# Splitting the row work of an attention stage into single steps, and taking its weighted row sums on VectorE

### What does this kernel compute?

```python
h = _layernorm(x, axis=-1) * (1 + ca) + sa
# _L0_attn_ref(h): window = 16
q = h @ Wq.T + bq; k = h @ Wk.T + bk; v = h @ Wv.T + bv
keep = j >= i - window
att = where(keep, einsum('btc,bsc->bts', q, k) / sqrt(C), NEG_INF)
y = einsum('bts,bsc->btc', softmax(att), v)
x = x + ga * (y @ Wo.T + bo)
```

### Which lines change?

The normalisation of a group is cut into `group_centred` and `group_scaled`, which go into steps of their own; the row sum gets a later step. These, and the statistics, are placed behind the step's remaining low parts and in front of `update`. The row sum becomes four VectorE operations with an accumulated output, in place of GpSimd's product and one VectorE reduction. GpSimd's addition of the value row goes tile by tile. The rows of batch 0 begin at step 24, two and then three to a step, instead of two from step 22. In the prologue the statistics of group 1 and the row sum of group 0 come earlier.

```diff
-        normed_at = [max(turned[p] - 2, -1) for p in range(NGR)]
-        key_part_at = [max(turned[p] - 1, 0) for p in range(NGR)]
-        stats_at = [-1, -1, 1, 3] + [5, 6, 7, 8]
+        stats_at = [-1, -1, 1, 4, 8, 10, 12, 13]
+        centred_at = [-1, -1, 2, 6, 11, 14, 18, 22]
+        scaled_at = [-1, -1, 3, 7, 12, 15, 19, 23]
+        key_part_at = [-1, 2, 5, 9, 14, 17, 21, 25]
...
-        ROWS_AT = 22
+        row_tiles = {24: range(0, 2), 25: range(2, 4), 26: range(4, 6), 27: range(6, 9), 28: range(9, 12), 29: range(12, 16)}
...
-                if p:
-                    pool.wait_ge(s["summed"], p)
-                nc.gpsimd.tensor_tensor(hw[:], hs[:, p % 2], over(wr[:], GT), ALU.mult).then_inc(s["weighed"], 1)
-                nc.gpsimd.tensor_tensor(m.x[:, group, :], m.x[:, group, :], over(m.vrow[:, GROUPS[p][0]], GT), ALU.add).then_inc(s["rowed"], 1)
+                for k in range(GT):
+                    t = tile(p) + k
+                    nc.gpsimd.tensor_tensor(m.x[:, t, :], m.x[:, t, :], m.vrow[:, GROUPS[p][0]], ALU.add).then_inc(s["rowed"], 1)
...
             def key_part(p):
 
                 dst = along[:, tile(p):tile(p) + GT]
-                dve.wait_ge(s["weighed"], p + 1)
+                dve.wait_ge(s["normed"], p + 1)
+                dve.wait_ge(s["raw_done"], 3)
                 dve.wait_ge(s["small_done"], 1)
-                nc.vector.tensor_reduce(dst, hw[:], AX, ALU.add).then_inc(s["summed"], 1)
-                dve.wait_ge(s["summed"], p + 1)
+                if p:
+                    dve.wait_ge(s["along"], p)
+                for k in range(GT):
+                    nc.vector.scalar_tensor_tensor(out=hw[:, k, :], in0=hs[:, p % 2, k, :], scalar=1.0, in1=wr[:], op0=ALU.mult, op1=ALU.mult,
+                                                   accum_out=dst[:, k:k + 1]).then_inc(s["weighed"], 1)
+                dve.wait_ge(s["weighed"], (p + 1) * GT)
                 nc.vector.tensor_scalar(dst, dst, m.kq[:], None, ALU.add).then_inc(s["along"], 1)
...
+            stats(1)
             dve.wait_ge(s["fold_in"], 64)
...
                     if job == ("k", 0, CH - 1):
                         weights_low(0)
-                if n < 0:
-                    key_part(0)
+                        key_part(0)
                 if n + 1 < NT:
                     maxima(n + 1)
                 if tiles_of_step(n - 2):
                     clamp(tiles_of_step(n - 2))
-                for p in range(1, NGR):
-                    if normed_at[p] == n:
-                        normalise(p)
                 for job in probs[EARLY:]:
                     low(job)
+                if n < 0:
+                    group_centred(1)
+                    group_scaled(1)
+                for p in range(2, NGR):
+                    if scaled_at[p] == n:
+                        group_scaled(p)
+                for p in range(1, NGR):
+                    if key_part_at[p] == n:
+                        key_part(p)
+                for p in range(2, NGR):
+                    if centred_at[p] == n:
+                        group_centred(p)
+                    if stats_at[p] == n:
+                        stats(p)
+                if n == GATED_AT + 1:
+                    weights_low(1)
                 for t in tiles_of_step(n):
                     modulate(t)
                 for t in tiles_of_step(n - 2):
                     finish_row(t)
                 if n >= 0:
                     update(n)
-                for p in range(1, NGR):
-                    if key_part_at[p] == n:
-                        key_part(p)
-                    if p >= 2 and stats_at[p] == n:
-                        stats(p)
-                if n == GATED_AT:
-                    weights_low(1)
```

More of the change, by code:

```diff
@@ L193, in attention, with step_of_row @@
         SQUARES_AT, HALF_AT, TURN_AT = 9, 19, 27
-        ROWS_AT = 22
+        row_tiles = {24: range(0, 2), 25: range(2, 4), 26: range(4, 6), 27: range(6, 9), 28: range(9, 12), 29: range(12, 16)}
+        row_steps = sorted(row_tiles)
         def tiles_of_step(n):
-            q = n - ROWS_AT
-            return range(2 * q, 2 * q + 2) if 0 <= q < NTB // 2 else range(0)
+            return row_tiles.get(n, range(0))
+        def step_of_row(t):
+            return next(i for i, n in enumerate(row_steps) if t in row_tiles[n])
         def jobs_of(n):
@@ L311, in _ @@
                 group = slice(tile(p), tile(p) + GT)
-                if normed_at[p] > SQUARES_AT + E - 1 >= normed_at[p - 1]:
+                if scaled_at[p] > SQUARES_AT + E - 1 >= scaled_at[p - 1]:
                     pool.wait_ge(s["clamped"], 1)
                     nc.gpsimd.tensor_tensor(ss[:], ss[:], m.neghalf[:, 0:E], ALU.pow).then_inc(s["se_powed"], 1)
-                if normed_at[p] > HALF_AT >= normed_at[p - 1]:
+                if scaled_at[p] > HALF_AT >= scaled_at[p - 1]:
                     half_gpsimd()
@@ L328, in _ @@
                 pool.wait_ge(s["normed"], p + 1)
-                if p:
-                    pool.wait_ge(s["summed"], p)
-                nc.gpsimd.tensor_tensor(hw[:], hs[:, p % 2], over(wr[:], GT), ALU.mult).then_inc(s["weighed"], 1)
-                nc.gpsimd.tensor_tensor(m.x[:, group, :], m.x[:, group, :], over(m.vrow[:, GROUPS[p][0]], GT), ALU.add).then_inc(s["rowed"], 1)
-            for q in range(NTB // 2):
-                pool.wait_ge(s["row_clamped"], q + 1)
-                nc.gpsimd.tensor_tensor(ssx[:, 2 * q:2 * q + 2], ssx[:, 2 * q:2 * q + 2], m.neghalf[:, 0:2], ALU.pow).then_inc(s["row_powed"], 1)
+                for k in range(GT):
+                    t = tile(p) + k
+                    nc.gpsimd.tensor_tensor(m.x[:, t, :], m.x[:, t, :], m.vrow[:, GROUPS[p][0]], ALU.add).then_inc(s["rowed"], 1)
+            for i, n in enumerate(row_steps):
+                some = slice(row_tiles[n][0], row_tiles[n][-1] + 1)
+                pool.wait_ge(s["row_clamped"], i + 1)
+                nc.gpsimd.tensor_tensor(ssx[:, some], ssx[:, some], m.neghalf[:, some], ALU.pow).then_inc(s["row_powed"], 1)
         @block.tensor
@@ L519, in high @@
                     if p == 0 and o == 0:
-                        act.wait_ge(s["weighed"], NGR)
+                        act.wait_ge(s["along"], NGR)
                         act.wait_ge(s["t_ready"], at["k", NGR - 1, CH - 1] + 1)
@@ L584, in _, with group_centred @@
         def _(dve):
-            def normalise(p):
+            def group_centred(p):
                 b, t0 = GROUPS[p][0], tile(p)
@@ L592, in normalise @@
                     dve.wait_ge(s["t_ready"], at["k", p - 2, CH - 1] + 1)
-                    dve.wait_ge(s["weighed"], p - 1)
+                    dve.wait_ge(s["along"], p - 1)
                 for k in range(GT):
@@ L597, in normalise, with group_scaled @@
                                                    op0=ALU.subtract, op1=ALU.mult).then_inc(s["centred"], 1)
+            def group_scaled(p):
+                b, t0 = GROUPS[p][0], tile(p)
                 for k in range(GT):
@@ L675, in update @@
                 dve.wait_ge(s["rden_done"], n + 1)
-                dve.wait_ge(s["rowed"], own_q(n)[0] + 1)
+                dve.wait_ge(s["rowed"], (own_q(n)[0] + 1) * GT)
                 dve.wait_ge(s["pv_done"], probs_to[n + 1])
@@ L740, in finish_row @@
             def finish_row(t):
-                dve.wait_ge(s["row_powed"], t // 2 + 1)
+                dve.wait_ge(s["row_powed"], step_of_row(t) + 1)
                 dve.wait_ge(s["gx_done"], 1)
@@ L755, in _ @@
                     if job == ("m", 0, 0):
-                        normalise(0)
+                        group_centred(0)
+                        group_scaled(0)
                     if job == ("m", 1, 0):
                         output_weights()
-                        stats(1)
                     if job == ("k", 0, CH - 1):
                         weights_low(0)
-                if n < 0:
-                    key_part(0)
+                        key_part(0)
                 if n + 1 < NT:
```

### What did one profiled run look like?

The page is one execution under the profiler, slowest core; times in us unless marked ns, Lnnn a source line. Parts: engine busy times, 40 slices in busy tenths (PEclk is TensorE's granted clock), DMA queues, the critical chain, the costliest instruction groups (busy, mean ns, idle before and its releaser), DMA issues. The chain is left out here.

```text
span 1830.0 us, 24948 instructions
## 1 busy us (share of the span) xinstructions
PE 1679.6 (92%) x9107; PEld 1368.3 (75%) x9107; DVE 1196.3 (65%) x2574; ACT 713.6 (39%) x1411; POOL 566.9 (31%) x436
## 2 busy tenths in 40 slices
PE   6889989999999999979964999999979999999996
PEld 4678877888866888857753888888746666898986
DVE  5776578764434656535666898999967634667673
ACT  2223333434323234424124566666511212445452
POOL 3211021000000003311351666666500021677764
PEclk8899999999999999989986999999989999999999
DMA  6000000010010000101016122122120013565553
GB/s 213 4 1 1 1 1 1 1 47 1 1 46 1 1 13 18 58 12 52 24 35 235 53 64 73 61 76 62 52 85 24 23 48 117 123 169 148 146 127 35
DMA packets 72913, 102.91 MB, mean 56 GB/s; under 512 B 14668, under 2 KB 53720, under 8 KB 72536
## 3 DMA queue, kind: packets, MB, share of 16 engines
q1 hardware_dynamic: 58840, 82.81, 13.7%
q0 software_dynamic: 12288, 17.31, 5.2%
q10 hardware_dynamic: 1664, 1.18, 0.2%
HBM read 77.19 MB, written 23.47 MB: 55 GB/s over the span
## 5 line engine op out<-in xcount | busy, mean ns | idle before, releaser
L1678 POOL DMA_INDIRECT k_xe<-rows_dram,idx x64 | 83.3, 1301 | 203.6 <-DVE idx L2467 134.5
L2532 POOL DMA_INDIRECT out<-k_eo,idx x64 | 117.3, 1832 | 75.4 <-DVE k_eo L2624 60.8
L1411 PE MATMUL d_pO<-d_sp,d_raw 128*128 128x257 f32 x512 | 116.0, 384 | 2.7 <-ACT d_raw L1258 2.7
L1411 PEld LDWEIGHTS d_pO<-d_sp,d_raw 128*128 128x128 f32 x512 | 96.9, 192 | 17.5 <-ACT d_raw L1258 3.5
L61 PE MATMUL b_pO<-b_vh,b_ph 128*128 128x256 f32 x302 | 89.7, 297 | 14.5 <-DVE b_pl L650 14.5
L535 ACT ACTIVATE b_p<-b_pS,b_nmax 128x2048 f32<-128x2048 f32 (+14 forms) x32 | 40.6, 1269 | 158.1 <-DVE b_nmax L668 158.1
L62 PE MATMUL b_pO<-b_vh,b_pl 128*128 128x256 f32 x302 | 87.0, 288 | 0.0
L63 PE MATMUL b_pO<-b_vl,b_ph 128*128 128x256 f32 x302 | 86.9, 288 | 0.0
L1821 ACT ACTIVATE g_dlm<-g_cumb,g_cs 128x128 f32<-128x128 f32 x256 | 78.4, 392 | 5.0 <-DMA g_cumb<-cum_dram 5.0
L331 POOL TENSOR_TENSOR b_hw<-b_hs,wr 128x1024 f32<-128x1024 f32 x8 | 19.6, 2450 | 178.2 <-DVE b_hs L601 178.1
L61 PE MATMUL k_po<-k_wh,k_hh 128*128 128x256 f32 x256 | 72.4, 283 | 2.1 <-issue 2.1
(11 more groups left out here) (472 smaller groups left out, 5270.8 us busy)
## 6 DMA issues: line engine op xcount, KB each, us to landing
g_cumb<-cum_dram SPq DMA_DIRECT2D x32, 512.0 KB, 3.9
k_wf<-in_WgT SPq DMA_DIRECT2D x16, 512.0 KB
k_wf<-in_WuT SPq DMA_DIRECT2D x16, 512.0 KB
k_wf<-in_WdT SPq DMA_DIRECT2D x16, 512.0 KB
rows_dram<-h_hx SPq DMA_DIRECT2D x32, 136.0 KB, 3.7
x<-in_x SPq DMA_DIRECT2D x8, 512.0 KB, 10.4
d_w<-in_w SPq DMA_DIRECT2D x4, 1024.0 KB, 6.2
uT_dram<-d_ug SPq DMA_DIRECT2D x16, 256.0 KB, 2.4
```

Source lines behind the costliest of these rows:

```text
L1411: last = nc.tensor.matmul(pO[:, t % 2, 0:PW], raw[e][:, t * P:(t + 1) * P], proc[e], start=e == 0, stop=e == E - 1)
L1678: nc.gpsimd.indirect_dma_start(out=m.xe[:, e % 2, t, :], out_offset=None, in_=m.rows, in_offset=bass.IndirectOffsetOnAxis(ap=column(m, e, ...
L2532: nc.gpsimd.indirect_dma_start(out=out, out_offset=bass.IndirectOffsetOnAxis(ap=column(m, e, t), axis=0), in_=eo[:, e % 2, t, :], in_offse ...
```

### What were the times without the change?

| what | value |
|---|---|
| median of 3 | 1835.07 us |
| the profiled execution | 1831.78 us, span 1830.0 us |
| PE busy | 1679.6 us (92%) |
| DVE (VectorE) busy | 1196.3 us (65%) |
| ACT (ScalarE) busy | 713.6 us (39%) |
| POOL (GpSimd) busy | 566.9 us (31%) |
| granted TensorE clock, mean | 0.964 |
| last tile's update in the attention begins | 405.1 us |

### What was expected?

TensorE was taken to set the attention's pace, standing still where VectorE is late with low parts. Savings of 10 us and about 5 us, less about 3 us of new delays, gave 12 us less: 1823 us, range 1810 to 1834 us.

### Faster or slower?

Change in run time: -1.4%.

After the change the kernel takes 1808.31 us (median of 4, 1806.87 to 1809.5) against 1834.03 us before (the three executions above and a fourth), a ratio of 0.9857 (95% interval 0.9835 to 0.9879): 26 us less, where 12 us were forecast. The traced execution took 1809.5 us.

The account below looks back on a forecast made before the run.

Parts of the forecast that it names:

- a net saving of 12 us: TensorE's waits for low parts: 10 us saved for probabilities, about 5 us for keys, about 3 us back as new delays.
- the 3 us set aside: Short steps, VectorE busy 32.1 us of 40 with little room: about 3 us come back as new delays.
- the keys' part: Row sum and statistics behind the update, ahead of the next key parts: about 5 of 13.3 us saved by moving them.
- VectorE's wait for TensorE's products in front of the update: VectorE idled 30.1 us in 20 waits there; a half normalisation of 1.9 us would mostly fit into such a wait.
- I count nothing for it: Granted clock of 0.88 in the short steps may rise a little with fewer stops; no gain counted.
- GpSimd's product was not on the path: GpSimd's 2.4 us product, its reduction a step later: leaving it out brings nothing by itself.
- the normalisation's length alone: Waits for probabilities' low parts, 14.5 us, put down to the normalisation between the maxima and remaining low parts; 10 us saved.
- The row sum's own price: Four VectorE operations of at least 0.48 us replace a 1.2 us reduction: 6 us for 8 groups, mostly in idle time.
- block of eight normalising operations: Normalisation between the maxima and remaining low parts: eight operations of 0.48 us, 3.8 us in one block, in six steps.
- the fear for them: Short steps: added VectorE work and later update delay low parts, cancelling the saving; 1838 us with crowded last rows; within 0.5%: 0.31.

### Why the prediction had the direction and only half of the size

**The main cause.** VectorE's row work (normalisation, row sums and statistics of the key groups) stood where TensorE waited behind it; in front of the update of the step's query tile it falls into time in which VectorE waits for TensorE, and that waiting fell from 30.1 to 10.1 us. Up to the attention's last update TensorE stood 12.9 us less and, at a higher clock, was busy 10.1 us less. With the row sum left on GpSimd and only the places and steps changed (those of the prologue, ahead of the first tile, and of the last rows included), the kernel takes 1814.7 us, 20 of the 26 us. With the change's row work moved back behind the update, its time is 0.995 of the kernel before instead of 0.9857: about 17 us go, somewhat more than the place alone is worth, since there each group's second half is done right before TensorE needs it. With the old, undivided steps, but in front of the update, it is 0.9886, so the division into steps is worth some 5 us, at the edge of the noise.

**Right: which stops, and nearly their sum, this with some luck.** The prediction named TensorE's stops for the low parts (what VectorE subtracts of each split operand) of probabilities (14.5 us) and of keys (13.3 us), and a net saving of 12 us from them. TensorE's idle time up to the last update fell by 12.9 us, from 51.5 to 38.6 us. The two kinds of stops fell by 9.9 and 4.4 us (predicted 10 and 5). What came back was 6.2 us and not the 3 us set aside: waits for a group's normalised rows rose from 1.1 to 5.0 us, and those for the low parts of embeddings in the last steps from 2.5 to 4.8 us. This was made up by 3.5 us in the prologue and first step that had not been foreseen (a wait of 3.6 us became 1.7, one of 2.0 became 0.4) and by 1.1 us less waiting for ScalarE's probabilities. Nor did the new places bring the keys' part by themselves: with them alone the keys' stops stayed at 13.2 us, with the row sum changed alone they were 15.6 us, and only both together brought 8.9 us. VectorE's wait for TensorE's products in front of the update was filled as foreseen.

**The step that failed: "I count nothing for it", the clock.** The prediction saw a granted clock of 0.88 in the short steps, the first query tiles of a batch, and left it out. It is worth nearly as much as the stops: the same 2196 matmuls kept TensorE busy for 343.5 us instead of 353.6 us, 10.1 us less, at a mean clock of 0.99 instead of 0.95. After a stop of 4.42 us in the kernel before, TensorE ran 3.7 us of unbroken work at 0.50 of its clock, 1.2 GHz. That the clock is a cause and not only a companion is shown by the kernel before with products that nothing reads laid into its eleven longest stops: VectorE still delivers late, TensorE does more, the clock is 1.00 from 40 to 120 us instead of 0.90, and the time falls by 12 us, to 1822.74 us (ratio 0.9933). The Trainium skill, "TensorE: Matmul & The Clock Gate", section "What's actually happening", says that "the default state is throttled, and activity releases the throttle"; this trace agrees, as products without any use took the clock from 0.90 to 1.00.

**The step that was wrong, with a smaller price: "GpSimd's product was not on the path".** Nobody waited for its result, but VectorE waited for its end. In the kernel before, six VectorE operations that read two tensors from SBUF were stretched while GpSimd ran its operations of 2.3 to 3.0 us: one on four columns took 2.33 us instead of 0.16 us. Together they lasted about 9 us longer than their like elsewhere in the traces, and three of the longest stops for probabilities' low parts (4.4, 3.0 and 2.6 us, 10 of the 14.5 us) followed such operations. So these were not the normalisation's length alone, as the prediction had it, and the work right ahead of them was not the normalisation but what came behind the update, such as a group's statistics ahead of the 3.0 us. With only the row sum taken from GpSimd and its addition cut into tiles the kernel takes 1826.21 us, 8 us less; added to the new places it brings about 6 us. The Trainium skill, "SBUF — State Buffer", section "Who interferes with whom", states it: "A DVE instruction with two SBUF inputs contends with a GpSimd instruction that reads SBUF". The trace agrees, and shows operations between them that read PSUM at their usual 0.4 us.

**The row sum's own price was over-estimated.** The prediction took at least 0.48 us for each of its four operations, 0.7 us more than the reduction for each group. In the kernel after they start 0.35 us apart:

```profile
61.82 0.43 DVE L621 SCALAR_TENSOR_TENSOR b_hw<-b_hs,wr 128x256 f32<-128x256 f32 x1
62.17 0.09 DVE L621 DVE_READ_ACCUMULATOR b_hw<-b_hs,wr 128x1 f32 x1
62.17 0.42 DVE L621 SCALAR_TENSOR_TENSOR b_hw<-b_hs,wr 128x256 f32<-128x256 f32 x1
```

Four take 1.5 us with the reading of the accumulator, against 1.2 us for the reduction. In the same way the prediction's block of eight normalising operations, put at 3.8 us, lasts 3.2 us in the kernel before, from 109.29 to 112.54 us:

```profile
109.29 1.67 DVE L596 SCALAR_TENSOR_TENSOR b_hs<-x,mean,mod 128x256 f32<-128x256 f32 x4
110.88 1.66 DVE L601 SCALAR_TENSOR_TENSOR b_hs<-b_hs,rstd,mod 128x256 f32<-128x256 f32 x4
```

**Where the gain fell, and where it was lost.** 3 us were set aside for new delays in the short steps. The largest new delay came in a long one: in step 12, with the scaled half and a group's statistics in one step, the kernel after has a stop of 3.35 us with low clock behind it, and loses 3.1 us against before:

```profile
171.56 1.97 PE L456 MATMUL b_pT<-ident,b_p 128*128 128x128 f32 x8 [3.35 <-DVE b_kl L647]
...
170.00:172.00 2.00, 0.44 (x2) 0.45 (x3) 1.97 (x4) 0.00 (x0) 0.46 (x1) 0.59 0.00 0
```

By the starts of the tiles' updates, 4.2 us of the lead are there at step 0, from the prologue, and 22.0 us at step 8: the short steps at the start of batch 0, where VectorE had little room, gained most, contrary to the fear for them. The denser rows of batch 0 gain 3.1 us in step 22 and lose 2.7 us in steps 27 to 30. How the prologue's 4.2 us divide among its alterations was not tried by itself; with the row sum left on GpSimd and behind the prologue's jobs 3.2 us of them are there.

### What carries over to other kernels?

Put an engine's side work where that engine waits for the bottleneck anyway, and not between its wait and the next thing the bottleneck needs; the division into pieces that fit the wait comes second. When a stop of TensorE is priced, look at the granted clock in the stretch behind it: here the lower clock was worth 10.1 us beside 12.9 us of standing, and even useless products in the stops gave 0.7%. An engine whose results nobody waits for may still hold up another: compare the durations of the same operation across the trace before calling it free.

### What did the runs show of the hardware?

- A short stop can cost nearly its length again. Stops of 1.8 us (ending at 191.7 us) and 2.6 us (ending at 260.2 us) in the kernel before were followed by stretches at 0.50; after the first, three stretches of 2 us ran at 0.88, 0.50 and 0.77. It is not a matter of the stop's length alone: with only the row sum changed, a stop of 3.32 us that ended at 259.9 us was followed by no loss of clock. What decides between them stays open here. A stretch behind the first stop, and one behind the last:

```profile
193.70:195.70 2.00, 2.00 (x6) 1.56 (x6) 0.81 (x3) 0.00 (x0) 0.00 (x0) 0.50 0.00 0
```

```profile
259.90:261.90 2.00, 1.96 (x10) 1.51 (x11) 1.52 (x3) 0.37 (x1) 2.00 (x2) 1.00 0.00 0
```

- GpSimd operations in short pieces do not free VectorE: five operations of about 0.16 us in a row took 0.53 to 0.76 us each beside GpSimd operations of one tile, where beside one of four tiles a single one took 2.33 us. One of the five, a scalar operation with one tensor read from SBUF (0.65 us), was held up too.
